# Partition-outermost layouts in HBM for x, the output and the expert weights of a gated cross-attention and mixture-of-experts block

## The chip, the cores and the metric

The kernel runs on 1 core of one Trainium2 chip. The metric is the time of one execution on the device in microseconds (us), as the median of several runs. The exchange of axes that this change adds is done by the host outside that time.

## The reference

For 64 batches of 128 tokens with 128 features, the block computes

```
x = x + tanh(g_xattn[0]) * xattn(layernorm(x), ctx_768, Wq, Wk, Wv, Wo)     # 16 heads of 8, 77 context rows of 96
x = x + tanh(g_ffn[0])   * ffn(layernorm(x), Wg, W11, W12, W2)

# ffn: the two best of 8 experts for each token
topk_scores, topk_idx = top_k(softmax(x @ Wg), 2)
topk_scores = topk_scores / (topk_scores.sum(-1) + 1e-8)
expert_out[e] = (silu(x @ W11[e]) * (x @ W12[e])) @ W2[e]                  # 128 -> 256 -> 128
out = sum over the two of topk_scores * expert_out[topk_idx]
```

Everything is float32. x is (64, 128, 128), W11 and W12 are (8, 128, 256), W2 is (8, 256, 128). The reference computes all experts for all tokens and picks; the kernel computes only the picked ones.

## The kernel before, in words

x stays in SBUF from start to end, in the tile `x_all` of 128 partitions (a token's index in its batch) by 64 batches by 128 features. `NB` is 64, `P`, `T` and `D` are 128, `E` is 8, `I` is 256, `CB` is 4. There are three stages.

**Attention.** A pipeline over the 64 batches, with several steps of fill (steps -4 to 11 written out, then a loop, then the drain). In step s PE, ACT, DVE and POOL each work on several batches at different lags. The tokens' rows, doubled, are scattered into `expert_in` in HBM by indirect DMAs of POOL (L644), sorted by expert. The loads of this stage are issued ahead on two queues. ACT's queue has the first two batches of x (L660), the first context tiles (L658), the mask row that goes to all partitions (L663) and the two gains (L664, L665). SP's queue has `wk_s`, `wv_s`, `wq_s` (L505), batches 2 to 5 of x, `wo_s` and `wg_s` (L508), then batches 6 to 15, 16 to 28, 29 to 45 and 46 to 63 of x (L501; the bounds are in the list `XC`), and then the weights of the experts, `w11` and `w12` (L511, L512) and eight loads for `w2` (L514). After those SP writes padding rows (L518) and waits for the table of tiles (L521).

In the fill of this stage DVE takes the statistics of a batch (L909, L938, L956, L957), POOL makes the scale and shift of the layernorm (L618, L621) and, in step -3 between two of those, its constants (`constants_of_values`, L546 to L566). ACT applies them (L687). ACT waits for the mask ahead of its work in step -2 and for the gains ahead of L673 in step -1.

**Experts.** 135 tiles of 128 sorted rows are loaded (L378), multiplied and gated, and scattered to `expert_out` (L395).

**The sum.** 16 chunks of `CB` = 4 batches, in a ring `yk` of 8 chunks. SP loads each chunk's two parts from `expert_out` (L1056), 256 KB each. ACT scales one part (L1082, four instructions of one batch each), DVE scales the other and adds x (L1094, four), then DVE adds both into `x_all` (L1099). SP stores the chunk (L1059, `store`). SP's queue has first the loads of 8 chunks, then in a loop: wait for a chunk's sum, load the chunk 8 further on, store this one; then the last 8 stores, each after its sum; then it waits for all stores (`s_out`) and the program ends.

In HBM x and the output are (batch, token, feature), so that for one partition the batches lie 64 KB apart and one batch gives 512 bytes. `expert_out` has its rows in the order token, batch: for one partition the four batches of a chunk lie together, 2 KB, and the next partition is 32 KB further on.

Of the kernel before, what the change touches and what calls it, by code (L numbers as in the profile page):

```python
# [5 lines left out]
P = 128  # L6
# [19 lines left out]


def flamingo_block(nc, x, ctx_in, mask, g_xattn, g_ffn, wq, wk, wv, wo, wg, w11, w12, w2, out):
    NB, T, D = x.shape
    C = ctx_in.shape[1]  # L30
    M = mask.shape[1]
    E, _, I = w11.shape
    KB = M - KA
    HPC = 8
    RB = HPC * KB
# [5 lines left out]
    IC = I // P  # L41
# [6 lines left out]
    with ExitStack() as es:  # L48
        def sb(name, shape, dt=F32):
            return es.enter_context(nc.sbuf_tensor(name, shape, dt))  # L50

        def sem(name):
            return es.enter_context(nc.semaphore(name))


        x_all = sb("x_all", [P, NB, D])
# [6 lines left out]
        w1_s = sb("w1_s", [P, E, 2 * I])  # L63
        w2_s = sb("w2_s", [P, E, IC, D])
# [42 lines left out]
        CB = 4  # L107
# [42 lines left out]
        s_x = [sem(f"s_x{i}") for i in range(6)]  # L150
        s_w = sem("s_w")
        s_wffn = sem("s_wffn")
# [62 lines left out]
        s_out = sem("s_out")  # L215
# [98 lines left out]
        XC = [0, 2, 6, LOOP0 + 4, 29, 46, NB]  # L314
# [3 lines left out]
        with ExitStack() as ps_es:  # L318
# [93 lines left out]
                run(act, experts, step)  # L412

            def experts_tensor(pe):
                pe.wait_ge(s_wffn, (2 + E) * 16)
                pe.wait_ge(s_tab, TAB_TILES)

                expert_of = {}

                def step(s):  # L420
                    if s.has(2):

                        pe.wait_ge(xe_in[s.slot(2, 8)], (s.turn(2, 8) + 1) * 16)
                        need(pe, s, xe_copied, -2)
                        pe.transpose(ps_x[s.par(0)][:, 0:P], xe[:, s.slot(2, 8), 0:D], ident[:, :]).then_inc(xe_done, 1)
                    if s.has(0):

                        need(pe, s, xe_copied, -2)
                        need(pe, s, w1_copied, -2)
                        need(pe, s, f_done, -4)  # L430
                        for c in range(2 * IC):
                            last = pe.matmul(ps_h[:, s.slot(0), c * P:(c + 1) * P], w1e[:, s.slot(0), c * P:(c + 1) * P],  # L432
                                             xeT[:, s.slot(0), :], start=True, stop=True)
                        last.then_inc(h_done, 1)
                    if s.off == 0:
                        load_experts(mybir.EngineType.PE, expert_of, 0, -2, s.j, s.looped)
                    if s.has(-2):

                        e = expert(expert_of, s.off - 2)
                        need(pe, s, f_done, -2)  # L440
                        need(pe, s, y_copied, -2)
                        for c in range(IC):
                            last = pe.matmul(ps_y[s.par(0)][:, 0:D], ff[:, s.slot(-2), c * P:(c + 1) * P],
                                             w2_s[:, bass.ds(e, 1), c, :].rearrange("p a n -> p (a n)"), start=(c == 0), stop=(c == IC - 1))
                        last.then_inc(y_done, 1)
                run(pe, experts, step)

            def experts_vector(dve):
                gate_links = [0]

                def link(ins):

                    gate_links[0] += 1
                    ins.then_inc(s_gate, 1)
                    dve.wait_ge(s_gate, gate_links[0])

                def gates():

                    dve.wait_ge(s_gate_exp, 1)
                    link(dve.tensor_reduce(out=gate_s[:, 0, :], in_=gate_d[:, :, :], axis=AX_X, op=ALU.add))  # L460
                    link(dve.tensor_tensor(out=gate_s[:, 1, :], in0=gate_d[:, :, 0], in1=gate_d[:, :, 1], op=ALU.add))
                    link(dve.scalar_tensor_tensor(out=gate_s[:, 2, :], in0=gate_s[:, 0, :], scalar=GATE_EPS, in1=gate_s[:, 1, :],
                                                  op0=ALU.mult, op1=ALU.add))
                    link(dve.reciprocal(out=gate_s[:, 0, :], in_=gate_s[:, 2, :]))
                    for k in range(TOPK):
                        link(dve.scalar_tensor_tensor(out=gate_w[:, k, :], in0=gate_d[:, :, k], scalar=gains[:, 1:2], in1=gate_s[:, 0, :],
                                                      op0=ALU.mult, op1=ALU.mult))

                expert_of = {}

                def step(s):
                    if s.has(0):

                        need(dve, s, silu_done)
                        need(dve, s, y_done, -2)
                        dve.tensor_tensor(out=ff[:, s.slot(0), :], in0=sg[:, s.par(0), :], in1=ps_h[:, s.slot(0), I:2 * I],  # L476
                                          op=ALU.mult).then_inc(f_done, 1)
                    if s.has(-2):

                        if s.looped or s.has(-6):  # L480
                            dve.wait_ge(y_out[s.slot(-2)], (s.turn(-6) + 1) * 16)
                        need(dve, s, y_done)
                        dve.tensor_copy(out=ye[:, s.slot(-2), :], in_=ps_y[s.par(0)][:, 0:D]).then_inc(y_copied, 1)  # L483
                    if s.off == 0:
                        load_experts(mybir.EngineType.DVE, expert_of, 1, 2, s.j, s.looped)
                    if s.has(2):

                        e = expert(expert_of, s.off + 2)
                        need(dve, s, h_done, -2)
                        dve.tensor_scalar(out=w1e[:, s.slot(2), :], in0=w1_s[:, bass.ds(e, 1), :].rearrange("p a n -> p (a n)"),  # L490
                                          scalar1=1.0, scalar2=None, op0=ALU.mult).then_inc(w1_copied, 1)
                dve.wait_ge(s_wffn, (2 + E) * 16)
                run(dve, experts, step)
                gates()

# [2 lines left out]
            @block.sync  # L498
            def _(sp):
                def load_x(k):  # L500
                    sp.dma_start(x_all[:, XC[k]:XC[k + 1], :],  # L501
                                 x[XC[k]:XC[k + 1], :, :].rearrange("b t d -> t b d")).then_inc(s_x[k], 16)

                for dst, src in ((wk_s[0:C, :], wk), (wv_s[0:C, :], wv), (wq_s[:, :], wq)):
                    sp.dma_start(dst, src).then_inc(s_w, 16)  # L505
                load_x(1)
                for dst, src in ((wo_s[:, :], wo), (wg_s[:, :], wg)):
                    sp.dma_start(dst, src).then_inc(s_wo, 16)  # L508
                for k in range(2, XN):
                    load_x(k)  # L510
                sp.dma_start(w1_s[:, :, 0:I], w11.rearrange("e h i -> h e i")).then_inc(s_wffn, 16)  # L511
                sp.dma_start(w1_s[:, :, I:2 * I], w12.rearrange("e h i -> h e i")).then_inc(s_wffn, 16)  # L512
                for e in range(E):
                    sp.dma_start(w2_s[:, e, :, :], w2[e, :, :].rearrange("(c i) h -> i c h", c=IC)).then_inc(s_wffn, 16)  # L514

                sp.wait_ge(s_pad, 1)
                for k in range(TILES_PAD):
                    sp.dma_start(expert_in[E * SLOTS + k * P:E * SLOTS + (k + 1) * P, :], padrow[:, :]).then_inc(s_tail, 16)  # L518

                sp.wait_ge(s_tab, TAB_TAIL)  # L520
                _, ends = nc.values_load_multi_w_load_instructions(  # L521
                    eint[0:1, 0, :], engines=[mybir.EngineType.SP], min_val=0, max_val=E * SLOTS - P,
                    skip_runtime_bounds_check_because="an expert has at most NTOK rows of its NTOK + P")
                for row in ends:
                    sp.dma_start(expert_in[bass.ds(row, P), :], padrow[:, :]).then_inc(s_tail, 16)
                sp.wait_ge(s_tail, (TILES_PAD + E) * 16)
                experts_sync(sp)
# [126 lines left out]
            def _(act):  # L654
# [2 lines left out]
                    src = ctx_in[bass.ds(s.n(lag), 1), :, :].rearrange("a c m -> (a c) m") if s.looped else ctx_in[s.n(lag), :, :]  # L657
                    act.dma_start(ctxT[:, k, :], src).then_inc(s_ctx[k], 16)  # L658

                act.dma_start(x_all[:, XC[0]:XC[1], :], x[XC[0]:XC[1], :, :].rearrange("b t d -> t b d")).then_inc(s_x[0], 16)  # L660
                for b in range(FIRST + 6):
                    load_ctx(Step(attend, 0, b, False), 0)
                act.dma_start(mask_u8[:, :, :].rearrange("p b m -> p (b m)"), mask.rearrange("b m -> (b m)").unsqueeze(0).to_broadcast([P, NB * M])).then_inc(s_mask, 16)  # L663
# [383 lines left out]
        with nc.Block() as block:  # L1047
            def chunk(t, j):
                return t[:, bass.ds(j * CB, CB), :]

            @block.sync
            def _(sp):
# [3 lines left out]
                        sp.dma_start(yk[:, c, k, :, :], src).then_inc(s_y[c], 16)  # L1056

                def store(j):
                    sp.dma_start(out[bass.ds(j * CB, CB), :, :].rearrange("b t d -> t b d"), chunk(x_all, j)).then_inc(s_out, 16)  # L1059

                for c in range(YR):
                    load(c, c)
# [67 lines left out]
```

## Time and profile before

| | |
|---|---|
| Median of 3 runs | 694.17 us (693.17 to 695.91) |
| The profiled execution's own time | 694.38 us |
| Span of that execution in the trace | 692.5 us |
| Attention stage | about 0 to 410 us |
| Experts | about 430 to 654 us |
| The sum | 654.4 to 692.5 us |
| Busy share of the span | PE 82%, DVE 76%, POOL 67%, ACT 65% |
| DMA | 60552 packets, 54.79 MB, mean 79 GB/s |

The span runs from the first to the last instruction in the trace; the execution's own time is 1.9 us more, which lies around it. Times of instructions below are from the span's start. A DMA has two times: when its queue (SPq, ACTq, POOLq) issued it, and how long after that its last bytes had landed. A packet is one contiguous piece that a DMA engine moves.

### The profile page before, as it was taken

To read this page: it belongs to the slowest core of one execution; us is meant where nothing else is said; L and a number is where in the kernel's file an instruction comes from. 1 tells how busy PE (TensorE), PEld (TensorE's weight loads), DVE (VectorE), ACT (ScalarE), POOL (GpSimd) and SP (SyncE) were. 2 spreads that over 40 slices of the span, in tenths; PEclk is the share of its full clock that TensorE was granted. 3 is DMA by queue.
4 is the path that set the end of the run, shared out by engine and by line. 5 is a ranking of instruction groups with operands and counts; after the bars stand their busy time and mean duration, and the time that the engine had idled before them with its cause. 6 is when DMAs were issued, how large, how long until landed. Compare 5 with 4: busy or idle time off the path is not lost. (4 is left out here: it accounts for less than half of the span.)

```text
span 692.5 us, 22545 instructions
## 1 busy us (share of the span) xinstructions
PE 569.6 (82%) x6555; PEld 480.7 (69%) x6556; DVE 528.2 (76%) x1761; ACT 450.1 (65%) x1115; POOL 464.0 (67%) x907
## 2 busy tenths in 40 slices
PE   3899999999999999999999720899999999989200
PEld 2677777777777777777777520789999999989100
DVE  3788988888888888888888535467778777866287
ACT  3689888888888888888888621334444444434074
POOL 6323777777777777777777666278888888868400
PEclk9999999999999999999999955799999999999755
DMA  8910111111111111111110002233333333322199
GB/s 227 303 44 23 42 39 41 36 40 40 40 40 40 40 40 40 40 37 40 40 36 27 26 29 63 59 84 89 83 90 88 85 86 89 92 73 82 60 361 326
DMA packets 60552, 54.79 MB, mean 79 GB/s; under 512 B 9261, under 2 KB 51058, under 8 KB 60512
## 3 DMA queue, kind: packets, MB, share of 16 engines
q1 hardware_dynamic: 44224, 30.18, 15.5%
q0 software_dynamic: 8416, 17.06, 7.4%
q10 hardware_dynamic: 7872, 7.06, 3.6%
q8 instruction: 20, 0.33, 0.2%
q14 instruction: 20, 0.16, 0.1%
HBM read 32.01 MB, written 22.71 MB: 79 GB/s over the span
## 5 line engine op out<-in xcount | busy, mean ns | idle before, releaser
L644 POOL DMA_INDIRECT expert_in<-pay,dest x128 | 130.5, 1019 | 52.9 <-issue 52.1
L395 POOL DMA_INDIRECT expert_out<-ye,to x135 | 136.7, 1013 | 31.8 <-POOL to L391 18.3
L432 PE MATMUL ps_s<-xeT,w1e 128*128 128x128 f32 x1080 | 146.0, 279 | 1.0 <-ACT xeT L406 0.4
L432 PEld LDWEIGHTS ps_s<-xeT,w1e 128*128 128x128 f32 x1080 | 133.0, 194 | 3.5 <-issue 2.0
L411 ACT ACTIVATE sg<-ps_s 128x256 f32<-128x256 f32 x135 | 51.7, 383 | 90.1 <-PE ps_s L432 90.1
L979 DVE TENSOR_TENSOR prob<-ps_s,smax 128x1024 f32<-128x1024 f32 (+1 forms) x128 | 96.4, 794 | 2.2
L476 DVE TENSOR_TENSOR ff<-sg,ps_s 128x256 f32<-128x256 f32 x135 | 56.9, 421 | 52.8 <-ACT sg L411 39.4
L971 DVE TENSOR_REDUCE smax<-ps_s 128x16 f32<-128x1232 f32 x64 | 91.7, 1434 | 2.4 <-PE ps_s L771 2.4
L618 POOL TENSOR_TENSOR rstd<-vare,neg_half 128x2 f32<-128x2 f32 x71 | 50.6, 713 | 53.4 <-DVE vare L957 53.3
L490 DVE TENSOR_SCALAR w1e<-w_s 128x512 f32 x135 | 76.5, 566 | 6.5 <-PE ps_s L432 4.6
L694 ACT ACTIVATE prob<-prob 128x1232 f32<-128x1232 f32 x64 | 78.0, 1219 | 0.0
L839 PE MATMUL ps_ao<-probT,vbd 104*32 104x128 f32 x1024 | 53.2, 279 | 14.2 <-ACT probT L708 14.2
L700 ACT ACTIVATE vkq<-ps_t 128x461 f32<-128x461 f32 x64 | 35.6, 556 | 32.2 <-PE ps_t L787 32.2
L834 PE MATMUL ps_ao<-probT,vbd 128*32 128x128 f32 x1024 | 53.5, 280 | 0.0
L798 PE MATMUL ps_ao<-ident,prob 128*128 128x128 f32 x256 | 41.1, 284 | 12.5 <-DVE onorm L948 8.8
L703 ACT ACTIVATE probT<-ps_ao 128x512 f32<-128x512 f32 x64 | 38.2, 597 | 17.1 <-PE ps_ao L798 15.6
L894 DVE SCALAR_TENSOR_TENSOR x_all<-ps_bw,gains,x_all 128x128 f32 (+1 forms) x64 | 22.5, 351 | 35.1 <-PE ps_bw L856 33.7
L839 PEld LDWEIGHTS ps_ao<-probT,vbd 104*32 104x32 f32 x1024 | 25.4, 109 | 31.3 <-ACT probT L708 31.3
L391 POOL TENSOR_TENSOR to<-xe,no_row 128x1 uint32<-128x1 uint32 x135 | 33.9, 251 | 17.5 <-DVE ye L483 14.9
L771 PE MATMUL ps_s<-kbd,vkq 32*128 32x308 f32 x512 | 45.2, 427 | 0.0
L612 POOL TENSOR_TENSOR vbd<-vkq,vhead 128x256 f32<-128x256 f32 x64 | 41.0, 641 | 5.1 <-ACT vkq L700 3.7
L798 PEld LDWEIGHTS ps_ao<-ident,prob 128*128 128x128 f32 x256 | 27.6, 143 | 22.7 <-issue 18.1
(147 smaller groups left out, 1511.9 us busy)
## 6 DMA issues: line engine op xcount, KB each, us to landing
xe<-expert_in SPq DMA_DIRECT2D x135, 66.0 KB
yk<-expert_out SPq DMA_DIRECT2D x32, 256.0 KB, 6.0
ctxT<-in_ctx ACTq DMA_DIRECT2D x64, 96.0 KB
out<-x_all SPq DMA_DIRECT2D x16, 256.0 KB, 5.5
expert_out<-ye,to POOLq DMA_INDIRECT x135
w_s<-in_L_ffn_W SPq DMA_DIRECT2D x2, 1024.0 KB, 10.5
expert_in<-pay,dest POOLq DMA_INDIRECT x128, 2.4
w_s<-in_L_ffn_W SPq DMA_DIRECT2D x8, 128.0 KB, 5.4
```

The lines of the kernel that those rows point to most:

```text
L395: pool.indirect_dma_start(out=expert_out[:, :], out_offset=bass.IndirectOffsetOnAxis(ap=to[:, s.slot(-3), :], axis=0), in_=ye[:, s.slot(-3 ...
L411: act.activation(sg[:, s.par(0), :], ps_h[:, s.slot(0), 0:I], ACT.Silu).then_inc(silu_done, 1)
L432: last = pe.matmul(ps_h[:, s.slot(0), c * P:(c + 1) * P], w1e[:, s.slot(0), c * P:(c + 1) * P], xeT[:, s.slot(0), :], start=True, stop=True)
L476: dve.tensor_tensor(out=ff[:, s.slot(0), :], in0=sg[:, s.par(0), :], in1=ps_h[:, s.slot(0), I:2 * I], op=ALU.mult).then_inc(f_done, 1)
L490: dve.tensor_scalar(out=w1e[:, s.slot(2), :], in0=w1_s[:, bass.ds(e, 1), :].rearrange("p a n -> p (a n)"), scalar1=1.0, scalar2=None, op0= ...
L644: pool.indirect_dma_start(out=expert_in[:, :], out_offset=bass.IndirectOffsetOnAxis(ap=dest[:, s.slot(-8), c:c + 1], axis=0), in_=pay[:, s ...
L694: act.activation(prob[:, s.par(-1), :], prob[:, s.par(-1), :], ACT.Exp).then_inc(exp_done, 1)
L798: last = pe.transpose(dst[:, (c % 4) * P:(c % 4 + 1) * P], pr[:, c * P:(c + 1) * P], ident[:, :])
L834: pe.matmul(ps_ao[j * OW:(j + 1) * OW, r * P:(r + 1) * P], vb[:, 0, c, :], probT[:, c * P:(c + 1) * P], start=True, stop=False)
L839: last = pe.matmul(ps_ao[j * OW:(j + 1) * OW, r * P:(r + 1) * P], vb[0:RB, 1, c, :], probT[0:RB, (NC_A + r) * P:(NC_A + r + 1) * P], start ...
L971: dve.tensor_reduce(out=smax[:, s.par(0), :].rearrange("p (g h) -> p g h", g=GROUPS), in_=sc, axis=AX_X, op=ALU.max).then_inc(max_done, 1)
L979: last = dve.tensor_tensor(out=part, in0=sc[:, :, :, lo:hi], in1=top.to_broadcast([P, GROUPS, HPG, hi - lo]), op=ALU.subtract)
```

## The change

The host hands over x as (token, batch, feature), W11 and W12 as (input feature, expert, hidden), and W2 as (row within a half, expert, half, feature), and exchanges the axes of the output back. In the kernel the access patterns of HBM lose their rearrangement; the tiles in SBUF are as before. The eight loads of `w2` become one, and the semaphore `s_wffn` is waited for at 3 DMAs' worth instead of 10.

```diff
-    NB, T, D = x.shape
+    T, NB, D = x.shape
...
-    E, _, I = w11.shape
+    _, E, I = w11.shape
...
             def experts_tensor(pe):
-                pe.wait_ge(s_wffn, (2 + E) * 16)
+                pe.wait_ge(s_wffn, 3 * 16)
...
-                dve.wait_ge(s_wffn, (2 + E) * 16)
+                dve.wait_ge(s_wffn, 3 * 16)
...
                 def load_x(k):
                     sp.dma_start(x_all[:, XC[k]:XC[k + 1], :],
-                                 x[XC[k]:XC[k + 1], :, :].rearrange("b t d -> t b d")).then_inc(s_x[k], 16)
+                                 x[:, XC[k]:XC[k + 1], :]).then_inc(s_x[k], 16)
...
-                sp.dma_start(w1_s[:, :, 0:I], w11.rearrange("e h i -> h e i")).then_inc(s_wffn, 16)
-                sp.dma_start(w1_s[:, :, I:2 * I], w12.rearrange("e h i -> h e i")).then_inc(s_wffn, 16)
-                for e in range(E):
-                    sp.dma_start(w2_s[:, e, :, :], w2[e, :, :].rearrange("(c i) h -> i c h", c=IC)).then_inc(s_wffn, 16)
+                sp.dma_start(w1_s[:, :, 0:I], w11).then_inc(s_wffn, 16)
+                sp.dma_start(w1_s[:, :, I:2 * I], w12).then_inc(s_wffn, 16)
+                sp.dma_start(w2_s[:, :, :, :], w2).then_inc(s_wffn, 16)
...
-                act.dma_start(x_all[:, XC[0]:XC[1], :], x[XC[0]:XC[1], :, :].rearrange("b t d -> t b d")).then_inc(s_x[0], 16)
+                act.dma_start(x_all[:, XC[0]:XC[1], :], x[:, XC[0]:XC[1], :]).then_inc(s_x[0], 16)
...
                 def store(j):
-                    sp.dma_start(out[bass.ds(j * CB, CB), :, :].rearrange("b t d -> t b d"), chunk(x_all, j)).then_inc(s_out, 16)
+                    sp.dma_start(out[:, bass.ds(j * CB, CB), :], chunk(x_all, j)).then_inc(s_out, 16)
```

On SP's queue at the start of the program, from the load of `wq_s` to the last of the experts' weights, the rows were before:

```order
L505 DMA wq_s<-in_L_xattn_Wq 128x128
L501 DMA x_all<-in_x 128x4x128
L508 DMA wo_s<-in_L_xattn_Wo 128x128
L508 DMA wg_s<-in_L_ffn_Wg 128x8
L501 DMA x_all<-in_x 128x10x128
L501 DMA x_all<-in_x 128x13x128
L501 DMA x_all<-in_x 128x17x128
L501 DMA x_all<-in_x 128x18x128
L511 DMA w_s<-in_L_ffn_W 128x8x256
L512 DMA w_s<-in_L_ffn_W 128x8x256
L514 DMA w_s<-in_L_ffn_W 128x2x128 x8
```

Nothing changes its place, the loads of x are now one run per partition, those of `w11` and `w12` keep their shape, and eight loads of `w2` are one. The same rows with the change:

```order
L505 DMA wq_s<-in_L_xattn_Wq 128x128
L501 DMA x_all<-in_x 128x512
L508 DMA wo_s<-in_L_xattn_Wo 128x128
L508 DMA wg_s<-in_L_ffn_Wg 128x8
L501 DMA x_all<-in_x 128x1280
L501 DMA x_all<-in_x 128x1664
L501 DMA x_all<-in_x 128x2176
L501 DMA x_all<-in_x 128x2304
L511 DMA w_s<-in_L_ffn_W 128x8x256
L512 DMA w_s<-in_L_ffn_W 128x8x256
L513 DMA w_s<-in_L_ffn_W 128x2048
```

On SP's queue in the sum, from the first loads of `yk` into the loop, the rows were before:

```order
L1051 UNCONDITIONAL_BRANCH
L1056 DMA yk<-expert_out 128x512 x16
L1063 UNCONDITIONAL_BRANCH
L1056 DMA yk<-expert_out 128x512 x2
L1059 DMA out<-x_all 128x4x128
```

With the change (lines from here on are one less) the store is 128 runs of 512 elements, as each load has been, and the order is the same:

```order
L1050 UNCONDITIONAL_BRANCH
L1055 DMA yk<-expert_out 128x512 x16
L1062 UNCONDITIONAL_BRANCH
L1055 DMA yk<-expert_out 128x512 x2
L1058 DMA out<-x_all 128x512
```

## Rows read from the trace of the kernel before

**Rows 1.** The page's slices: busy tenths in 40 equal parts of the span.
```profile
PE   3899999999999999999999720899999999989200
...
DMA  8910111111111111111110002233333333322199
```
**Rows 2.** Windows: length, PE, PEld, DVE, ACT, POOL busy, PE clock, DMA share, GB/s.
```profile
8.00:12.00 4.00, 2.08 (x10) 1.50 (x8) 1.69 (x9) 1.42 (x5) 2.95 (x10) 1.00 0.92 252
...
60.00:90.00 30.00, 28.32 (x387) 21.68 (x385) 27.17 (x97) 26.96 (x64) 20.19 (x45) 1.00 0.12 37
```
**Rows 3.** Groups by line in the sum, 661.6 to 688.6 us.
```profile
L1082 ACT ACTIVATE yk<-yk,gate_w 128x128 f32<-128x128 f32 x60 | 19.2, 390 | 7.9 <-DMA yk<-expert_out 7.4
L1094 DVE SCALAR_TENSOR_TENSOR yk<-yk,gate_w,x_all 128x128 f32<-128x128 f32 x60 | 17.0, 345 | 1.2 <-DMA yk<-expert_out 1.1
L1099 DVE TENSOR_TENSOR x_all<-yk 128x512 f32 x15 | 10.4, 692 | 0.6
```
**Rows 4.** The timeline of the sum: first and last work of DVE, SP's stores.
```profile
661.59 1.14 DVE L1094 SCALAR_TENSOR_TENSOR yk<-yk,gate_w,x_all 128x128 f32<-128x128 f32 x4 [1.14 <-DMA yk<-expert_out]
...
679.85 9.10 SPq L1059 DMA_DIRECT2D out<-x_all  x9
...
687.86 0.69 DVE L1099 TENSOR_TENSOR x_all<-yk 128x512 f32 x1
```
**Rows 5.** The waits of SP's queue.
```profile
SPq L521 <- DVE eint L1011: 388.4, 1, 388.4
...
SPq L1047 <- DMA out<-x_all: 3.2, 1, 3.2
```
**Rows 6.** The DMA view of 686 to 690 us.
```profile
DMA packets 2688, 1.33 MB, mean 334 GB/s; under 512 B 83, under 2 KB 2688, under 8 KB 2688
```
**Rows 7.** The DMA view of 664 to 679 us.
```profile
DMA packets 5067, 5.78 MB, mean 385 GB/s; under 512 B 352, under 2 KB 2879, under 8 KB 5066
```
**Rows 8.** The DMA view of 688.6 to 692.5 us; an issue's last number is us to landing.
```profile
DMA packets 1436, 0.71 MB, mean 182 GB/s; under 512 B 53, under 2 KB 1436, under 8 KB 1436
...
out<-x_all SPq DMA_DIRECT2D x1, 256.0 KB, 3.6
```
**Rows 9.** The DMA view of the whole span: issues, KB each, median us to landing.
```profile
mask_u<-in_mask_BxS_bf ACTq DMA_DIRECT2D x1, 616.0 KB, 7.0
x_all<-in_x SPq DMA_DIRECT2D x1, 256.0 KB, 7.6
x_all<-in_x ACTq DMA_DIRECT2D x1, 128.0 KB, 2.5
...
wk_s<-in_L_xattn_Wk SPq DMA_DIRECT2D x1, 48.0 KB, 2.1
...
gains<-in_g_ffn ACTq DMA_DIRECT2D x1, 0.5 KB, 7.2
```
**Rows 10.** The timeline of the fill, 0.7 to 12 us.
```profile
2.28 0.45 ACTq L663 DMA_DIRECT2D mask_u<-in_mask_BxS_bf  x1
...
3.24 0.45 ACTq L665 DMA_DIRECT2D gains<-in_g_ffn  x1
...
3.50 0.28 DVE L909 BATCH_NORM_STATS2 bnst<-x_all 128x6 f32<-128x128 f32 x1
...
9.70 0.19 POOL L621 TENSOR_TENSOR shift<-neg_mean,rstd 128x2 f32<-128x2 f32 x1
...
11.89 0.20 ACT L673 ACTIVATE gains<-gains 128x2 f32<-128x2 f32 x1
```
**Rows 11.** The instructions of x_all: who waited for it (us, times).
```profile
  DVE bnst L909: 1.7, 1
  DVE lrt L902: 1.2, 1
```
**Rows 12.** The issues of w2 at the start, and the first use of the weights.
```profile
23.24 8.00 SPq L514 DMA_DIRECT2D w_s<-in_L_ffn_W  x8
...
L490 DVE TENSOR_SCALAR w1e<-w_s x135: 416/662/704, 432.1 to 640.9; 128x512 f32 x135
```

More of the change, by code:

```diff
@@ L1122 @@
             a = np.ascontiguousarray(np.concatenate([a[:, :, :KA], a[:, :, :KA], *rest, pad], axis=2))
+        if name in ("x", "L0_ffn_W11", "L0_ffn_W12"):
+            a = np.ascontiguousarray(a.transpose(1, 0, 2))
+        if name == "L0_ffn_W2":
+            a = np.ascontiguousarray(a.reshape(a.shape[0], -1, P, a.shape[2]).transpose(2, 0, 1, 3))
         arrays[f"in_{name}"] = a
@@ L1128 @@
     r = run_bass_kernel_spmd(nc, [arrays], core_ids=[0])
-    return r.results[0]["out"]
+    return np.ascontiguousarray(r.results[0]["out"].transpose(1, 0, 2))
```

## The prediction
> **What bounds the kernel now.** I read the slices first [rows 1]. PE is busy at 9 tenths through nearly the whole of the attention and of the experts, while the DMA engines are busy in tenths of 0 to 3. DMA is at 8 or 9 in two places only: the first two slices (to about 35 us) and the last two (from 658 us). The windows say the same of the attention loop: from 60 to 90 us PE is busy 28.3 of 30 us and the DMA share is 0.12 [rows 2]. The change touches only loads issued in the first 32 us and the stores of the sum, so only the two ends of the program can move.
>
> In the sum I asked which engine is without a gap. DVE starts its second chunk at 661.59 us and ends its last instruction at 687.86 + 0.69 = 688.55 us [rows 4]. In that stretch its two groups are busy 17.0 + 10.4 us, and of the idle time the 1.1 us put down to a load lies ahead of the second chunk, as the timeline shows [rows 3, 4]. ACT does wait for loads (7.4 us), but ACT has only 19.2 us of work in 27 us [rows 3], and DVE is not made late by it. So from 661.6 to 688.5 us DVE's arithmetic sets the time, not the DMA engines, full as they are. Behind it one thing is left: the last store, issued at 688.6 us (SP's last issue ends at 679.85 + 9.10 = 688.95 [rows 4]), lands 3.6 us later, and SP waits 3.2 us for it [rows 5, 8].
>
> At the start I asked what waits for x. Two instructions do: DVE 1.2 us for batches 0 and 1, and 1.7 us for batches 2 to 5 [rows 11]. The first wait starts a chain: DVE's statistics at 3.50 us, POOL's scale, POOL's constants, and POOL's next shift at 9.70 us, for which ACT waits [rows 10]. The second wait is covered, because DVE's next result goes through POOL behind that shift, and is used by PE only after a conversion by ACT that the same shift has held up.
>
> **The last store, and the stores before it.** Between 686 and 690 us only stores move: 2688 - 83 packets of 512 bytes, 1.33 MB at 334 GB/s [rows 6]. A store of 262144 bytes then takes 0.785 us of all engines. For 2 KB pieces I take the stretch from 664 to 679 us, where loads in 2 KB pieces and stores mix: of 5067 packets 352 are semaphore writes, 2879 - 352 = 2527 have 512 bytes (1.29 MB, which take 3.87 us at 334 GB/s), and the other 4.48 MB have 15 - 3.87 = 11.1 us, so 403 GB/s [rows 7]. A store in 2 KB pieces takes 0.65 us, 0.13 us less. That is 2.1 us of DMA time over 16 stores, and it is not to be subtracted from the span, since DVE covers it: it only empties the queue. The Trainium skill, in DMA: Bandwidth & Descriptors, Why small descriptors are slow (HBM only), has about 3 cycles of overhead per packet beside one per 32 bytes. My estimate from that page is 4 x 19 = 76 cycles against 67, 12% less, or 0.09 us for each store; 15 of them would still empty the queue, and the sum would come out less than 0.1 us higher. The row has 17%, a little more than the page.
>
> What the last store finds in front of it: in the window from its issue to the end there are 1436 - 53 = 1383 data packets, 512 of them its own, so 871 others, 0.446 MB, or 1.3 us at 334 GB/s [rows 8]. The 15 stores before it save 15 x 0.13 = 2.0 us, more than that. So it should find the engines free. The landing of a 256 KB transfer on nearly free engines no row shows. From the 128 KB load of x, which lands in 2.5 us [rows 9], take off its own 0.39 us (131072 bytes at 334 GB/s) and add 0.65: 2.8 us. From the 48 KB load of `wk_s`, 2.1 us [rows 9]: 2.1 - 0.15 + 0.65 = 2.6 us. I take 2.7 us, so 0.9 us less than 3.6. Bounds: if the wait is not for the queue but for slow engines among the 16, only the store's own 0.13 us goes; if it lands as fast as the 48 KB load, 1.5 us goes.
>
> **The first load of x.** It goes from 256 pieces of 512 bytes to 128 of 1 KB. Its bytes alone take 0.39 us at 334 GB/s and 0.33 at 403, and it takes turns with the small weights on SP's queue. I take 0.1 us off its 2.5 us. Bounds: nothing, and 0.4 us, at which it would be as fast as `wk_s` [rows 9]. POOL carries the gain through the fill one for one. If it were the full 0.4 us, the mask would be next: it lands at 2.28 + 7.0 = 9.3 us, and ACT needs it when the shift is there, at 9.89 us [rows 9, 10], 0.6 us of room.
>
> **The rest costs or gives nothing.** The other loads of x (4 MB less the first) go out in larger pieces and land some us sooner, but no later batch of x is waited for [rows 11]. `w11` and `w12` keep pieces of 1 KB, because the tile in SBUF alternates between them. `w2` has one issue instead of eight: SP then stands earlier at L521, where it waits 388.4 us [rows 5], and the weights are first used at 432 us [rows 12]. Without this cover the eight issues, which hold SP's queue for 8.0 us [rows 12], would give back up to seven eighths of that; with it, nothing. The new wait at 3 DMAs' worth has the same meaning as the old one and passes at once.
>
> **The sum.** -0.9 (last store) - 0.1 (first load) = -1.0 us. The profiled execution would go from 694.38 to 693.4 us; it lies 0.2 us above the median of the runs, so the median goes from 694.17 to 693.2 us. From the bounds of the two terms it is 692.3 to 694.0. A measurement of this kernel can tell about 0.5% (3.5 us) from no change, so this is a forecast of no change that can be told.
>
> **Rivals.**
>
> *The DMA engines set the end.* They are full from 661 us to 690 us, and one could take the whole 2.1 us of DMA time off: 694.2 - 2.1 - 0.1 = 692.0 us. For it: ACT waits for loads 7.4 us [rows 3]. Against it: DVE has no gap in the stretch, so loads that come sooner move ACT alone. 0.08.
>
> *The big pieces crowd out ACT's queue at the start.* The mask (lands 9.3 us, needed at 9.9) and the gains (3.24 + 7.2 = 10.4, needed at 11.9) [rows 9, 10] share the 16 engines with x on SP's queue, whose pieces grow from 512 bytes to 2 and 5 KB. If all 256 KB of batches 2 to 5 got ahead of the mask, that would be 1.0 us at the 252 GB/s of that time [rows 2], and the 640 KB of the next load ahead of the gains another 2.6 us: the gains would land at 14.0 us, 2.1 us late, and the time would be 694.2 - 1.0 + 2.1 = 695.3 us. Against it: the pieces of the mask, 4928 bytes, are the largest now, and both gains are issued ahead of that 640 KB load. The Trainium skill, in DMA: Bandwidth & Descriptors, Queues, rings and completion order, says that an engine takes turns between its queues packet by packet, which is the rule by which larger packets on one queue take share from another; no row here shows the turns themselves. 0.08.
>
> *The stores become slow.* The new output has partitions 32 KB apart, a power of two, where 64 KB lay together before. If such writes ran at half the rate, 16 stores would take 12.6 us more. The queue has no slack (1.3 us of backlog at the end), so all of it shows: 694.2 + 12.6 - 0.1 = 706.7 us. It decides from the point where a store takes over 0.9 us. Against it: the loads from `expert_out` have exactly this pattern, 2 KB at 32 KB pitch, and run at 403 GB/s [rows 7]; only that these are writes is new. The same page, the Trainium skill's DMA: Bandwidth & Descriptors, Latency and other measured facts, has copies lose rate at row pitches of 2 MiB and more, and not at 512 KiB, which speaks against this rival too; no run here has such a pitch. 0.04.
>
> *The pieces do not change.* A DMA may be cut as before whatever the pattern. Then nothing moves: 694.2 us. Against it: the loads of `yk` have the shape that the stores get, and are cut into 2 KB. 0.03.
>
> **How the numbers follow.** The forecast has 0.72, the rivals 0.08, 0.08, 0.04 and 0.03, and 0.05 is for what I have not thought of, half on each side. The time is the forecast's, 693.2 us. The cases but the slow stores lie between 692.0 and 695.3; single runs lie from 1.0 us under to 1.7 us over their median, of which a median of several keeps a part. I give 691.3 to 695.6. Faster by over 0.5% (under 690.7): 0.06, from the unnamed causes and the scatter of runs around the lowest cases. Slower by over 0.5% (over 697.6): 0.07, the slow stores 0.04 and the same leftovers. Within: 0.87.
>
> **What the changed profile would show.** Right: stores of 2 KB pieces, so some 6100 packets fewer in the sum; DVE's last L1099 ending about 0.1 us sooner than 688.55; the last store landing in 2.7 us instead of 3.6; ACT's waits for loads in the sum shorter than 7.4 us; the first x landing in 2.4 us; DVE's wait for batches 2 to 5 shorter, with nothing behind it moving. Wrong: DVE in the sum with waits for a load; the last store at 3.4 us or more with an empty queue ahead of it (then the tail is latency and not backlog); ACT's L673 or L687 waiting for the gains or the mask; or a shift of more than 1 us anywhere between 35 and 654 us, for which I have no cause.

## The result and the profile after

The changed kernel takes 691.6 us (median of 22 runs, 689.17 to 694.34), the kernel before, beside it on the same chip, 693.52 us (22 runs, 691.45 to 696.28). The ratio is 0.9967, 95% interval 0.9954 to 0.998: a gain of 2.3 us, 1.4 to 3.2. The interval leaves 1.000 out, so there is a gain, and it is too small for the bound of 0.5% that the prediction took. The profiled execution has a span of 689.7 us and took 691.46 us.

The page's slices, as in [rows 1]: no slice differs by more than a tenth.

```profile
PE   3899999999999999999999720799999999999300
...
DMA  7800111111111111111110002233333323323199
```

The groups of the sum, of the same length of time as [rows 3] (660.3 to 687.3 us). DVE's work is the same to 0.1 us; ACT still waits 7.0 us for loads (7.4 before).

```profile
L1081 ACT ACTIVATE yk<-yk,gate_w 128x128 f32<-128x128 f32 x60 | 19.1, 390 | 7.4 <-DMA yk<-expert_out 7.0
L1093 DVE SCALAR_TENSOR_TENSOR yk<-yk,gate_w,x_all 128x128 f32<-128x128 f32 x60 | 17.0, 345 | 1.7 <-DMA yk<-expert_out 1.6
L1098 DVE TENSOR_TENSOR x_all<-yk 128x512 f32 x15 | 10.4, 692 | 0.6
```

The timeline of the sum, as in [rows 4]: first loads, DVE's second chunk, its last add.

```profile
653.06 9.95 SPq L1055 DMA_DIRECT2D yk<-expert_out  x18
...
660.26 1.14 DVE L1093 SCALAR_TENSOR_TENSOR yk<-yk,gate_w,x_all 128x128 f32<-128x128 f32 x4 [1.58 <-DMA yk<-expert_out]
...
674.14 13.45 SPq L1058 DMA_DIRECT2D out<-x_all  x9
...
686.54 0.69 DVE L1098 TENSOR_TENSOR x_all<-yk 128x512 f32 x1
```

From the second chunk to the last add it is 686.54 + 0.69 - 660.26 = 26.97 us; before it was 688.55 - 661.59 = 26.96. DVE sets this stretch, and the shorter stores do not shorten it. (In the profiles of the eleven other runs below that keep the sum and DVE's work in it, among them those with 512-byte stores, it is 26.96 to 27.04 us.) What they do is let SP get ahead: it starts on its last nine stores at 674.14 us instead of 679.85, and from there waits for DVE. The waits of SP's queue, as in [rows 5]:

```profile
SPq L520 <- DVE eint L1010: 398.4, 1, 398.4
...
SPq L1058 <- DVE x_all L1098: 9.9, 7, 1.4
...
SPq L1046 <- DMA out<-x_all: 1.7, 1, 1.7
```

The last wait fell from 3.2 to 1.7 us. The wait scatters, as the runs below show, but the two layouts of the output stay apart: where all 16 stores are alike, it is 2.8 to 3.7 us in five profiles with the old one, and 1.7 us in six and 2.4 us in a seventh with the new one, so 1.4 us lie between their means. The DMA view of the last stretch, from 687.25 us, answers to [rows 8]: of the 163 packets left, 20 are semaphore writes and 143 are data, of which 128 are the last store's. The last store finds 15 ahead of it, where 871 of 512 bytes were before.

```profile
DMA packets 163, 0.29 MB, mean 120 GB/s; under 512 B 20, under 2 KB 20, under 8 KB 163
...
out<-x_all SPq DMA_DIRECT2D x1, 256.0 KB, 2.0
```

While there is a backlog, the engines move 404 GB/s in this layout (680 to 686 us, the first row) where in the same window before, with a mix of 512-byte and 2 KB pieces, they moved 372 (the second row is the kernel before). The prediction had 403 for 2 KB pieces.

```profile
DMA packets 1329, 2.42 MB, mean 404 GB/s; under 512 B 147, under 2 KB 147, under 8 KB 1329
```

```profile
DMA packets 2908, 2.23 MB, mean 372 GB/s; under 512 B 137, under 2 KB 2379, under 8 KB 2908
```

At the start, DMA issues with their time to landing, as in [rows 9]:

```profile
mask_u<-in_mask_BxS_bf ACTq DMA_DIRECT2D x1, 616.0 KB, 6.0
x_all<-in_x SPq DMA_DIRECT2D x1, 256.0 KB, 6.0
x_all<-in_x ACTq DMA_DIRECT2D x1, 128.0 KB, 2.6
...
gains<-in_g_ffn ACTq DMA_DIRECT2D x1, 0.5 KB, 7.8
```

And the fill, as in [rows 10]; SP issues its four large loads of x in 2.5 us (13.3 before):

```profile
3.59 0.28 DVE L908 BATCH_NORM_STATS2 bnst<-x_all 128x6 f32<-128x128 f32 x1
3.59 2.51 SPq L501 DMA_DIRECT2D x_all<-in_x  x4
...
8.21 0.29 DVE L908 BATCH_NORM_STATS2 bnst<-x_all 128x6 f32<-128x128 f32 x1
...
9.79 0.20 POOL L620 TENSOR_TENSOR shift<-neg_mean,rstd 128x2 f32<-128x2 f32 x1
...
11.98 0.20 ACT L672 ACTIVATE gains<-gains 128x2 f32<-128x2 f32 x1
```

DVE's 1.7 us of waiting for batches 2 to 5 is gone (statistics at 8.21 us instead of 9.76), and nothing behind it moved: POOL's shift and ACT's gains are 0.09 us later than before, as are DVE's first statistics, behind a first load of x that landed 0.1 us later and not sooner. Both differences are within the scatter: over all profiles of this case the first load lands in 2.5 to 2.7 us in either layout, and the wait for batches 2 to 5 is 0 to 1.7 us with x as before and 0 to 1.0 us with the new x.

Of the 2.8 us between the two spans, 1.5 us is the tail, the time behind DVE's last add (692.5 - 688.55 = 3.95 us against 689.7 - 687.23 = 2.47 us), and 1.3 us was there before the sum began (first load of `yk` at 653.06 us instead of 654.37). My theory was that only the first is the change's, and the second is scatter between executions. The rival was that the loads of x or of the weights bring it.

### The profile page after: what moved, and what is told of

The parts are those of the page before. It is cut to its first block and busy times, and to the rows that moved or that the text cites. A ratio compares the mean times of both kernels' runs of the same rounds, so it can differ in the third digit from the quotient of the medians.

```text
span 689.7 us, 22536 instructions
## 1 busy us (share of the span) xinstructions
PE 566.4 (82%) x6555; PEld 477.6 (69%) x6556; DVE 527.7 (77%) x1761; ACT 450.2 (65%) x1115; POOL 464.5 (67%) x907
## 5 line engine op out<-in xcount | busy, mean ns | idle before, releaser
L391 POOL TENSOR_TENSOR to<-xe,no_row 128x1 uint32<-128x1 uint32 x135 | 34.8, 257 | 16.6 <-DVE ye L483 13.9
```

## The experiments

### The parts one by one

`n1_before` is the kernel before, with no edit.

> The kernel before, without an edit, for how far two of its executions lie apart. Theory (the gain is the last store's queue, and the 1.3 us by which the changed kernel was ahead when its sum began are scatter between executions): ratio 1.000, and in this profile the start of the sum (first load of yk) lies anywhere from 652.5 to 656 us, with the step in PE's matmul durations near 26 us at another moment than in the first profile. Rival (the loads of x and of the weights bring the 1.3 us): this profile starts its sum within 0.3 us of 654.4 us, as the first one did.

Measured: 1.0009 (0.9991 to 1.0026). Its sum began at 654.30 us, which is what the rival had written: this profile did not show the scatter that I expected ahead of the sum. It showed some in the tail, with 3.7 us instead of 3.2:

```profile
SPq L1047 <- DMA out<-x_all: 3.7, 1, 3.7
```

PE's step, of which the expectation speaks, is taken up below.

`e1_out_only`:

```diff
-                    sp.dma_start(out[bass.ds(j * CB, CB), :, :].rearrange("b t d -> t b d"), chunk(x_all, j)).then_inc(s_out, 16)
+                    sp.dma_start(out[:, bass.ds(j * CB, CB), :], chunk(x_all, j)).then_inc(s_out, 16)
```

> Only the output's layout is changed; x and the weights as before. Theory: all of the systematic gain is here, 1.4 us: ratio 0.998; the last store lands in 2.1 to 2.3 us instead of 3.6; DVE's stretch from the second chunk to the last add stays 27.0 us. Rival (the loads at the start bring part of it): ratio 0.998 too, but the two kernels below lie at 0.998 or lower as well. Rival (DMA engines set the sum): the DVE stretch shrinks by 1 us or more.

Measured: 0.9978 (0.9957 to 0.9998), SP's last wait:

```profile
SPq L1047 <- DMA out<-x_all: 1.7, 1, 1.7
```

DVE's stretch from the second chunk, at 660.71, to the last add, at 686.99 + 0.69, is 26.97 us. The ratio and the stretch came out as the theory had them; the last store landed in 2.0 us, a little sooner than the 2.1 to 2.3 expected. The rival that the DMA engines set the sum is gone.

`e2_x_only` has the loads of x changed (L501 and L660), and x alone exchanged by the host.

```diff
-                                 x[XC[k]:XC[k + 1], :, :].rearrange("b t d -> t b d")).then_inc(s_x[k], 16)
+                                 x[:, XC[k]:XC[k + 1], :]).then_inc(s_x[k], 16)
...
```

> Only the layout of x is changed. Theory: ratio 1.000, last store still 3.6 us, first statistics of DVE within 0.1 us of 3.50. Rival (fewer and larger packets in the first 32 us let the fill run ahead): 0.6 to 1.3 us less, ratio 0.998 to 0.999, and the first smax-to-x_all chain (first residual add) at 34.0 us instead of 34.5 in the profile.

Measured: 0.9988 (0.9968 to 1.0007), which fits both. SP's last wait was 3.6 us, and the first residual add, DVE's first instruction that adds attention's result to x, came at 34.2 us instead of 34.5, in the rival's direction.

`e3_weights_only` has L511 to L514 changed.

```diff
...
-                for e in range(E):
-                    sp.dma_start(w2_s[:, e, :, :], w2[e, :, :].rearrange("(c i) h -> i c h", c=IC)).then_inc(s_wffn, 16)
+                sp.dma_start(w2_s[:, :, :, :], w2).then_inc(s_wffn, 16)
```

> Only the layouts of the experts' weights are changed, with one load of w2 instead of eight. Theory: ratio 1.000, last store still 3.6 us. Rival (the weights' loads end sooner and free the fill, or the experts' stage gets its 0.7 us from them): ratio 0.999 and the experts' stage 0.7 us shorter.

Measured: 1.0007 (0.9989 to 1.0025). No gain of the weights' layout and the seven issues fewer can be seen; the interval allows 0.8 us of gain and 1.7 us of loss. SP's last wait was 2.8 us, although this kernel's stores are as before: one wait by itself scatters by some tenths of a us.

### Is there a gain ahead of the sum?

In the first profiles both kernels with the new x had their first residual add early (34.0 and 34.2 us instead of 34.4 or 34.5), and with it went something else: the four transposes of PE near 25.5 us took less than 1.06 us. Here PE's matmuls step to half their spacing. The two transposes of L806 take 26.78 - 26.35 = 0.43 us to the next group in the first rows (the kernel before), and 26.32 - 26.10 = 0.22 us in the second rows (the changed kernel). That is the ratio of 1.2 to 2.4 GHz, but the granted clock is 1.00 (2.4 GHz) from 22 to 28 us in both profiles, so it does not show this step.

```profile
25.50 1.06 PE L798 MATMUL ps_bw<-ident,prob 128*128 128x128 f32 x4
26.35 0.64 PE L806 MATMUL ps_c<-ident,prob 128*104 128x128 f32 x2
26.78 0.42 PE L818 MATMUL ps_t<-ident,xn 128*128 128x128 f32 x1
```

```profile
25.59 0.68 PE L797 MATMUL ps_bw<-ident,prob 128*128 128x128 f32 x4
26.10 0.38 PE L805 MATMUL ps_c<-ident,prob 128*104 128x128 f32 x2
26.32 0.27 PE L817 MATMUL ps_t<-ident,xn 128*128 128x128 f32 x1
```

So the second round asked whether x moves this step.

> The changed kernel again, without an edit. Theory (1.5 us at the last store, the rest scatter): ratio 0.998, the last store's wait 1.7 us again, and PE's second group of four prob transposes near 25.6 us at 1.06 us, as in the kernels whose x is as before. Rival (the layout of x moves PE's clock step in the fill and so gives 0.3 to 0.6 us every time): that group again under 0.9 us, the first residual add at 34.2 us or sooner, ratio 0.997.

> Output and x in the new layouts, the weights as before. Theory: ratio 0.998, like the output alone. Rival (x gives 0.3 to 0.8 us too): ratio 0.997, and in the profile the first residual add at 34.2 us or sooner.

Measured: 0.9948 (0.9929 to 0.9966) and 0.9961 (0.9946 to 0.9976). In both profiles those four transposes took 1.06 us again, as the theory had it; in `l2_last_large` and `e1_again`, below, whose x is as before, they took 0.89 and 0.70 us, and their first residual adds came at 34.2 and 34.1 us. The step's moment does not follow the layout:

```profile
25.55 0.89 PE L798 MATMUL ps_bw<-ident,prob 128*128 128x128 f32 x4
```

But both ratios lay lower than the 0.998 expected. And the changed kernel's last wait in `n2_after` was 2.4 us, not 1.7 again, so the same kernel's last store can land 0.7 us later:

```profile
SPq L1046 <- DMA out<-x_all: 2.4, 1, 2.4
```

So I asked again, with the parts side by side.

> Only the layout of x again, since its first interval (0.9968 to 1.0007) leaves both readings open. Theory (x moves nothing; what differs between profiles ahead of the sum is the moment at which PE's clock steps, and that falls anywhere): ratio within 0.0015 of 1.000, the first residual add at 34.0 to 34.5 us, and the distance from the first residual add to the last smax 353.6 us, as in all profiles so far. Rival (x brings 0.7 us): ratio 0.999 or lower with an interval that leaves 1.000 out.

> Only the output's layout again. Theory: ratio 0.9975 (1.7 us at the last store), SP's last wait 1.7 us. Rival (x brings the rest of the changed kernel's gain): this one stays at 0.9975 while the changed kernel beside it, again, is at 0.996.

> The changed kernel once more, beside the two with one layout each on the same chip. Theory: 0.9975, the same as the output's layout alone within 0.001. Rival: 0.996.

Measured: x alone 1.0004 (0.9986 to 1.0022), the output alone 0.9969 (0.9952 to 0.9986), both with the weights 0.9964 (0.9943 to 0.9986). For x alone no gain can be seen this time (its first residual add, at 34.8 us, was even later than expected), and the output alone is within 0.001 of the whole, as the theory said. Yet 0.9964 is also what the rival had written for the whole, and two things left a doubt. The sum began at 652.2 to 654.4 us in the profiles of kernels with x and the output changed, and at 654.1 to 656.4 us in those with none or one. And if one gain for each layout is fitted to the 245 run times of the kernels with no, one or several new layouts, with a base time of its own for each group of runs that were taken together, the output gives 1.8 us (1.3 to 2.3), x gives 0.5 us (0.0 to 1.0) and the weights 0.1 us (-0.5 to 0.7). So both kernels were cut off behind the experts: they leave out the loads, the scaling, the adds and the stores of the sum, and store only the first four batches of `x_all`, as the attention left them.

```diff
-                for c in range(YR):
-                    load(c, c)
...
-                sp.wait_ge(s_out, NCH * 16)
+                store(0)
+                sp.wait_ge(s_out, 16)
```

> The kernel before without its last stage: loads, scaling and adds of the sum left out, and of the output only the first four batches stored, as they are after the attention. Theory (nothing ahead of the sum gains): its time and that of the next kernel agree within 0.5 us. Rival (the changed loads gain 1.3 us ahead of the sum): this one is 1.3 us slower than the next.

> The changed kernel without its last stage, in the same way. Theory: the same time as the kernel before without its last stage, within 0.5 us. Rival: 1.3 us less.

> The kernel before without its last stage again, so that the two stand against each other with twice the runs: theory, within 0.5 us of the other; rival, 1.3 us slower.

> The changed kernel without its last stage again: theory, within 0.5 us of the other; rival, 1.3 us less.

Measured: the kernel before 658.70 us (mean of 11 runs), the changed one 658.72 us (mean of 10), each with a standard error of about 0.4 us, so a difference of 0.0 us with a 95% interval of about 1.1 us to each side. The rival's 1.3 us lies outside it; a gain of half a us does not. The single store at the end is part of these times, and it is itself 0.5 us shorter in the changed kernel, so ahead of it the changed kernel was, if anything, 0.5 us slower. Ahead of the sum no gain could be found. The store on engines with nothing else to do is a measurement of its own, and came out the same in both profiles of each kernel; 512-byte pieces first, then 2 KB:

```profile
SPq L1047 <- DMA out<-x_all: 2.2, 1, 2.2
```

```profile
SPq L1046 <- DMA out<-x_all: 1.7, 1, 1.7
```

### Backlog or the last store's own pieces?

`l1_last_small` is the changed kernel with its last store in small pieces, `l2_last_large` the kernel before with its last store in large ones; the other 15 stay. The edit of the first (the second has `out_last` without the rearrangement):

```diff
-                    store(c)
+                    if c < NCH - 1:
+                        store(c)
+                    else:
+                        sp.dma_start(out_last.rearrange("b t d -> t b d"), chunk(x_all, c)).then_inc(s_out, 16)
```

> The changed kernel, with only the last of its 16 stores in pieces of 512 bytes (to a tensor of its own, which the host puts behind the others). Theory (the tail was backlog of the 15 stores before): SP's last wait 1.8 us, 0.1 us longer than in the changed kernel. Rival (the tail is what 512 pieces of the last store itself cost, in descriptors or receipts): 3.2 us, as before the change.

> The kernel before, with only the last of its 16 stores in pieces of 2 KB (to a tensor of its own). Theory (backlog): SP's last wait stays at 3.0 to 3.5 us. Rival (the last store's own pieces): 1.7 us.

Measured: ratios 0.9953 (0.9939 to 0.9966) and 0.999 (0.9973 to 1.0006). SP's last wait was 1.9 us in the first and 3.0 us in the second:

```profile
SPq L1046 <- DMA out_last<-x_all: 1.9, 1, 1.9
```

```profile
SPq L1047 <- DMA out_last<-x_all: 3.0, 1, 3.0
```

The rival had 3.2 for the first and 1.7 for the second. The first lies below every wait of a kernel with 15 small stores (2.8 to 3.7 us), the second above every wait of one with 15 large ones (1.7 to 2.4 us). So what left the tail goes nearly all with the 15 stores before: it was a queue. The last store's own pieces make 0.2 us in these two profiles, which is less than the same kernel's scatter, and 0.5 us in the cut-off kernels.

### Taking work off DVE

`v1_pool_quarter` goes on from the changed kernel: POOL, idle in the sum, does the last add for the first batch of each chunk, and SP waits for both.

```diff
-                        dve.tensor_tensor(out=x1, in0=yk[:, c, 0, :, :], in1=yk[:, c, 1, :, :], op=ALU.add).then_inc(s_sum, 1)
+                        dve.tensor_tensor(out=x1[:, 1:CB, :], in0=yk[:, c, 0, 1:CB, :], in1=yk[:, c, 1, 1:CB, :], op=ALU.add).then_inc(s_sum, 1)
...
+                        pool.wait_ge(s_half_sum, j * YR + (c + 1))
+                        pool.wait_ge(s_scaled, j * YR + (c + 1))
+                        pool.tensor_tensor(out=x_all[:, bass.ds(j * (YR * CB) + c * CB, 1), :].rearrange("p a d -> p (a d)"),
+                                           in0=yk[:, c, 0, 0, :], in1=yk[:, c, 1, 0, :], op=ALU.add).then_inc(s_sum2, 1)
```

> The changed kernel, with the last add of one batch in four of the sum given to POOL, which stands idle there. DVE's add falls from 0.69 to about 0.52 us for each of 16 chunks. Theory (DVE's arithmetic sets the sum, and the DMA engines have only a little room behind it, now that the stores are 0.13 us each shorter): the sum is 1 to 2 us shorter, since after that the DMA engines set it, ratio to the kernel before 0.994 to 0.996. Rival (POOL and DVE get in each other's way, as DVE's instructions of 1.4 us beside POOL's memset in the fill suggest): no gain or a loss, ratio 0.997 or higher.

Measured: 0.999 (0.997 to 1.0009) to the kernel before, so it gives back most of the gain. The groups of its sum (660 to 690 us):

```profile
L1105 DVE SCALAR_TENSOR_TENSOR yk<-yk,gate_w,x_all 128x128 f32<-128x128 f32 x60 | 19.6, 386 | 1.0 <-DMA yk<-expert_out 0.8 <-issue 0.2
...
L1093 POOL TENSOR_TENSOR x_all<-yk 128x128 f32 x15 | 10.8, 722 | 17.7 <-DVE yk L1105 14.7 <-ACT yk L1084 3.1
L1110 DVE TENSOR_TENSOR x_all<-yk 128x384 f32 x15 | 8.4, 558 | 0.6
```

DVE's add is 0.13 us shorter, but its scaling instructions next to POOL's add take 386 ns on average instead of 345: 4 x 0.041 = 0.16 us more for each chunk. From the second chunk to the last add it is 687.05 + 0.56 - 659.86 = 27.75 us instead of 26.97:

```profile
659.86 1.14 DVE L1105 SCALAR_TENSOR_TENSOR yk<-yk,gate_w,x_all 128x128 f32<-128x128 f32 x4 [0.83 <-DMA yk<-expert_out]
...
687.05 0.56 DVE L1110 TENSOR_TENSOR x_all<-yk 128x384 f32 x1
```

The rival is right: DVE is slower beside POOL's add. No kernel run that computes the whole result is faster than the changed one by more than the intervals.

## Why the prediction was right or wrong

**What bounds the two ends.** Right. The stretch from DVE's second chunk to its last add is 26.96 or 26.97 us in the profiles of the kernel before, of the changed kernel and of the output alone, and within 0.1 us of that in the others that leave DVE's work as it is. The 2.1 us of DMA time that the stores save are covered by DVE, and only the tail behind it shrinks. The rival by which the DMA engines set the end is refuted by the same number.

**The pieces and their rate.** Right: 403 GB/s was worked out for 2 KB pieces, 404 measured. That they agree to 1 GB/s is in part luck, as the same working from the mixed pieces of 680 to 686 us would give 423. In the DMA view of the sum 12.60 MB are moved in 6914 packets instead of 13058, 6144 fewer. The page's estimate (12% less time, from the Trainium skill, DMA: Bandwidth & Descriptors, Why small descriptors are slow (HBM only)) was below the row's 17%; either empties the queue, so no run tells them apart by the time.

**The last store.** The mechanism was right and its size wrong; this is the term that missed. I took 2.7 us for the landing and measured 2.0, so 1.6 us went and not 0.9. With the new output it landed in 2.0 us in six of seven profiles, and in 2.7 in `n2_after`. That it was backlog, with a small part from its own pieces, is shown by the two kernels above. The 2.7 us came from loads at the start (2.5 us for 128 KB, 2.1 us for 48 KB), which I called nearly free engines. They were not, since both queues issue one DMA after another there; whether that made these loads slow, or that they are loads and not stores, no run separates. The upper bound, 1.5 us, was where the value belonged. For the store's own pieces on an idle queue the 0.13 us, which is the difference of the rates alone, was low as well: 0.5 us by the cut-off kernels.

**The first load of x.** The 0.1 us did not come: 2.6 us to landing instead of 2.5, and 2.5 to 2.7 us in all profiles of either layout. Fewer pieces did not bring it sooner. The wait for batches 2 to 5 was shorter on average and moved nothing, as forecast; `e1_out_only` had no such wait with x as before, and its shift of POOL came at 9.77 us against 9.70.

**The rest at nothing.** Not refuted for the weights (1.0007) and for x (0.9988 and 1.0004), as far as these intervals reach; the fit to all runs leaves x up to 1.0 us.

**No change that can be told.** This verdict of the prediction missed. By its own rule the ratio of 0.9967 is within 0.5%, but the interval leaves 1.000 out: with 22 runs on each side a difference of 0.2% can be told, and the bound I had put down was that of a few runs. The sum, -1.0 us, was too small: the tail gives 1.5, and the interval asks for at least 1.4 and allows 3.2. That 691.6 us still lies inside the range given, 691.3 to 695.6, is owed to the allowance for rivals and scatter, not to the sum. Whether the change gives something beyond its 1.5 us stays open. Of the six ratios of kernels with the new output as a whole, between 0.9948 and 0.9978, five lie below the 0.9978 that 1.5 us would give. The one other place that the profiles point at is ahead of the sum, with x and the output both changed, and the pair without the sum rules out 1.3 us there, but not a few tenths.

**The rivals.** The DMA engines setting the end: refuted by the stretch. Slow stores: refuted, stores at 32 KB pitch run at 404 GB/s. ACT's queue crowded out: the mask landed at 2.19 + 6.0 = 8.2 us, and the gains at 3.15 + 7.8 = 10.9 us, 0.5 us later than before but 1.0 us ahead of their use. In the other profiles the gains took 6.7 to 7.3 us with x as before and 6.5 to 8.5 with the new x. The 8.5 us of `n2_after` made them land at 11.65 us, only 0.15 us ahead of their use at 11.80:

```profile
gains<-in_g_ffn ACTq DMA_DIRECT2D x1, 0.5 KB, 8.5
```

A little of the crowding may be there, then; it has cost nothing so far, with less room than I had thought. The rule that an engine takes turns between queues packet by packet, a packet being there a group of several descriptors (the Trainium skill, DMA: Bandwidth & Descriptors, Queues, rings and completion order), would make the small gains wait so, though no run here shows the turns. The pieces unchanged: refuted by the packet counts.

## What to carry to other kernels

Where a saturated queue stands behind a busy engine, faster transfers shorten only what comes after that engine's last instruction; read the backlog ahead of the last store (packets in the window from its issue, minus its own) before counting bytes. A landing time from the crowded start of a program is no price for a transfer on free engines. A shorter wait is worth nothing where the waiting engine's result goes through another one that is late anyway. And one profile of each kernel is not enough to share out a change of 2 us: the same kernel's last wait was 1.7 us in one profile and 2.4 us in another.

## What was not expected of the hardware

In the fill PE's matmuls go over to half their spacing, with the granted clock at 1.00 on both sides, at a moment that differs between executions by more than half a microsecond, also between two of the same kernel. With it and with what else differs ahead of the sum, the sum began anywhere from 652.2 to 656.4 us, more than the whole effect of this change; a single pair of profiles would have given the layout of x a gain that it doesn't have. An add on POOL beside DVE's scaling lengthened that by 12% (345 to 386 ns on average). A single store of 256 KB on idle engines was waited for 1.7 us in 2 KB pieces and 2.2 us in 512-byte pieces, each twice.
